# Four conditional layers on eight cores: stores of 64 partitions, a later layer 1 LoRA, 24 landing slots

**Profile.** One profiled execution on the slowest core, in us unless ns is written; L12 is line 12 of the kernel. 1 busy time (PEld: TensorE's weight loads), 2 busy tenths in 40 slices (PEclk: granted clock), 3 DMA queues, 4 the chain that ended last, 5 costly groups with the idle time before them and its releaser, 6 DMA issues.

```text
span 119.9 us, 1384 instructions; the slowest of 8 cores (112.0 to 119.9 us)
## 1 busy us (share of the span) xinstructions
PE 95.1 (79%) x538; PEld 70.0 (58%) x538; DVE 44.8 (37%) x71; ACT 35.3 (29%) x49; POOL 44.5 (37%) x51
## 2 busy tenths in 40 slices
PE   4697999899739919999999999999999999800000
PEld 4554888688427809999999999733333346400000
DVE  5252858466991077998790211011011111000000
ACT  4124555447640099695501110100101010200000
POOL 2014998899898463173303030335370000000000
PEclk9999999999975695999999999999999999997555
DMA  2989999989989999969999998369999981111110
GB/s 56 217 269 298 359 303 323 256 239 239 265 260 254 232 404 320 285 120 328 322 342 306 342 336 260 148 150 339 344 295 288 368 338 53 52 51 51 50 49 29
DMA packets 6656, 28.60 MB, mean 239 GB/s; under 512 B 866, under 2 KB 1242, under 8 KB 4730
## 3 DMA queue, kind: packets, MB, share of 16 engines
q0 software_dynamic: 2928, 17.89, 47.2%
q1 hardware_dynamic: 3722, 10.63, 30.4%
HBM read 27.45 MB, written 1.05 MB: 238 GB/s over the span
## 4 chain that ended last, share of the span: by engine, by line
PE 50%; POOL 16%; DMA 15%; ACT 3%; issue 3%; SPq 1%; POOLq 0%
PE psum L780 23%; PE psum L750 13%; DMA a_stage<-a,index_sb 8%; DMA raw<-wa 7%; POOL a_stage L331 7%; PE psum L754 6%; POOL raw L352 5%; PE psum L738 4%; POOL w_stage L331 2%; ACT upper L422 2%; PE psum L708 2%; POOL b_stage L331 1%; PE psum L766 1%; PE psum L765 1%; ACT a_split L428 1%
## 5 line engine op out<-in xcount | busy, mean ns | idle before, releaser
L331 POOL DMA_INDIRECT raw<-w,index_sb x17 | 17.1, 1008 | 30.6 <-PE psum L754 19.2
L780 PE MATMUL psum<-raw,x 128*64 128x512 f32 (+1 forms) x160 | 27.7, 507 | 0.0
L549 DVE TENSOR_TENSOR lower<-raw,upper 128x1024 fp32r<-128x1024 f32 x15 | 18.4, 1245 | 9.0 <-ACT upper L422 7.3
L780 PEld LDWEIGHTS psum<-raw,x 128*64 128x64 f32 x160 | 11.4, 137 | 16.0 <-issue 12.8
L422 ACT CAST upper<-raw 128x1024 fp32r<-128x1024 f32 x15 | 15.4, 1049 | 9.3 <-POOL raw L352 9.3
L620 DVE TENSOR_TENSOR raw<-raw,ident_plain 128x256 f32<-128x256 f32 x15 | 6.0, 423 | 30.8 <-DMA raw<-w,index_sb 30.8
L700 PE MATMUL psum<-upper,xs 128*128 128x512 f32 x56 | 15.2, 412 | 1.9 <-ACT upper L422 1.9
L352 POOL TENSOR_TENSOR raw<-raw,ident_plain 128x128 f32<-128x128 f32 x16 | 12.4, 780 | 11.1 <-DMA raw<-first 6.6
L700 PEld LDWEIGHTS psum<-upper,xs 128*128 128x128 f32 x56 | 10.8, 198 | 5.3 <-issue 3.0
L750 PE MATMUL psum<-x,upper 128*128 128x256 f32 x64 | 10.3, 284 | 0.0
L700 PE MATMUL psum<-lower,xs 128*128 128x512 f32 x28 | 8.7, 429 | 2.0 <-DVE lower L549 2.0
(11 more groups left out here) (65 smaller groups left out, 80.6 us busy)
## 6 DMA issues: line engine op xcount, KB each, us to landing
raw<-wa SPq DMA_DIRECT2D x15, 512.0 KB, 6.6
raw<-xt SPq DMA_DIRECT2D x3, 256.0 KB, 7.5
out<-raw SPq DMA_DIRECT2D x3, 256.0 KB
raw<-first SPq DMA_DIRECT2D x1, 555.5 KB, 4.8
raw<-w,index_sb POOLq DMA_INDIRECT x17, 11.6
raw<-first SPq DMA_DIRECT2D x1, 256.0 KB, 6.7
out<-raw SPq DMA_DIRECT2D x2, 128.0 KB
a_stage<-a,index_sb POOLq DMA_INDIRECT x8
```

The costliest lines, as they stand in the source:

```text
L331: return nc.gpsimd.indirect_dma_start(out=to, out_offset=None, in_=table, in_offset=bass.IndirectOffsetOnAxis(ap=index_sb[0:rows_in, colum ...
L549: nc.vector.tensor_tensor(split(chunk, LO), raw_chunk(chunk), split(chunk, HI), ALU.subtract).then_inc(w_lo, 1)
L780: op = nc.tensor.matmul(y2_ps(b, n)[h * ROWS:(h + 1) * ROWS], x2[:, k, b * ROWS:(b + 1) * ROWS], raw_chunk(chunk)[:, h * BANK + cols.start ...
```

**Old kernel.**

| what | us |
|---|---|
| median of 3 runs (121.32 to 122.2) | 121.66 |
| the profiled execution | 122.17 |
| its span, slowest core (core 3) | 119.9 |
| spans of the 8 cores | 112.0 to 119.9 |
| TensorE busy | 95.1 |
| VectorE busy | 44.8 |
| ScalarE busy | 35.3 |
| GpSimd busy | 44.5 |

**Reference program.**

```python
# layer 0 and 1: a shared weight W, a bias, and a LoRA pair chosen by id (rank 16)
x = x + (x @ W0.T + bias0 + scale[id0] * ((x @ A0[id0].T) @ B0[id0].T))
x = x + (x @ W1.T + bias1 + (x @ A1[id1].T) @ B1[id1].T)
# layer 2: a whole 1024 x 1024 matrix per batch, chosen by id
x = x + einsum('bsi,boi->bso', x, W2[id2])
# layer 3: a 64 x 64 matrix per batch that mixes the 64 rows
x = x + einsum('bct,bcd->bdt', x, W3[id3])
```

**Change tried.** It has four parts.

- A result is stored by two transfers of 64 partitions (one per half of the features) in place of one whose outermost dimension is that half. VectorE copies the last part out, and ScalarE's queue issues its second transfer. The results get a place of their own, over the space of `xs`, as does `x2`.
- Layer 1's `lora_a` (the split of the A rows) moves behind the mixing on ScalarE and VectorE.
- On both, layer 0's low values come ahead of or with `lora_b`, and weights 7 ahead of them; on GpSimd the gathers and folds are ordered anew (folds 6 to 8 ahead of the layer 1 gathers).
- 24 landing slots in place of 20 and 10 upper slots in place of 12; a layer 2 gather from the fourth pair on waits until the pair three before it has landed.

```diff
 CHUNKS = FIRST2 + B * KT
-SLOT_OF_PAIR = {0: FIRST2, 1: FIRST2 + 2, 2: 0, 3: None, 4: 2, 5: 4, 6: 6, 7: 8, 8: 10, 9: 12, 10: 14,
-                11: FIRST2, 12: FIRST2 + 2, 13: 0, 14: 2, 15: 4}
-FRONT = 3
-AFTER = {11: 0, 12: 1, 13: 2, 14: 4, 15: 5}
-RAWS, UPPERS = 20, 12
+SLOT_OF_PAIR = {0: FIRST2, 1: FIRST2 + 2, 2: FIRST2 + 4, 3: FIRST2 + 6, 4: 0, 5: 2, 6: 4, 7: 6, 8: None, 9: 8, 10: 10,
+                11: 12, 12: 14, 13: FIRST2, 14: FIRST2 + 2, 15: FIRST2 + 4}
+FRONT = 8
+AFTER = {13: 0, 14: 1, 15: 2}
+RAWS, UPPERS = 24, 10
 AHEAD = 3
+PAIRS_AHEAD = 3
 PAIRS_OF = KT // 2
 PAIRS2 = B * PAIRS_OF - 1
 SINGLES = (CHUNKS - 2, CHUNKS - 1)
...
         xs = sb("xs", [P, KT, 2, TOK], F32R)
-        x2 = sb("x2", [P, KT, TOK], F32)
+        xs_at = nc.sbuf_base - 8 * KT * TOK
+        x2 = nc.alloc_sbuf_tensor_at("x2", [P, KT, TOK], F32, offset=xs_at)
+        results = nc.alloc_sbuf_tensor_at("results", [P, B * BANK], F32, offset=xs_at + 4 * KT * TOK)
         x1 = sb("x1", [P, KT, 2, TOK], F32R)
...
         y0_done, left_rows, right_rows = sem("y0_done"), sem("left_rows"), sem("right_rows")
         mix_done, x1_hi, x1_lo = sem("mix_done"), sem("x1_hi"), sem("x1_lo")
         y1_done, x2_ready = sem("y1_done"), sem("x2_ready")
-        y2_done, out_ready, stored = sem("y2_done"), sem("out_ready"), sem("stored")
+        y2_done, out_ready, last_ready, stored = sem("y2_done"), sem("out_ready"), sem("last_ready"), sem("stored")
         PARTS = [[slice(0, BANK)]] * (B - 1) + [[slice(0, BANK // 2), slice(BANK // 2, BANK)]]
...
         def result(b, n):
-            return raw[:, b * BANK + PARTS[b][n].start:b * BANK + PARTS[b][n].stop]
+            return results[:, b * BANK + PARTS[b][n].start:b * BANK + PARTS[b][n].stop]
         def landed(chunk):
             if chunk < FIRST2:
...
                 used(eng, FIRST2 + 2 * AFTER[pair] + second)
             elif SLOT_OF_PAIR[pair] < FIRST2:
                 used(eng, SLOT_OF_PAIR[pair] + second)
+        LAST_PART = (B - 1, len(PARTS[B - 1]) - 1)
+        def out_ready_at(b, n):
+            return (last_ready, 1) if (b, n) == LAST_PART else (out_ready, parts_before(b) + n + 1)
+        def store(eng, b, n, h):
+            cols = PARTS[b][n]
+            eng.dma_start(out[b][:, h * BANK + cols.start:h * BANK + cols.stop],
+                          result(b, n)[h * ROWS:(h + 1) * ROWS]).then_inc(stored, 16)
         block = ctx.enter_context(nc.Block())
...
             load(*range(10, FIRST2))
             place_biases(1)
             for b in range(B):
-                for n, cols in enumerate(PARTS[b]):
-                    sp.wait_ge(out_ready, parts_before(b) + n + 1)
-                    sp.dma_start(out[b].rearrange("r (h n) -> h r n", h=2)[:, :, cols],
-                                 result(b, n)).then_inc(stored, 16)
-            sp.wait_ge(stored, 16 * parts_before(B))
+                for n in range(len(PARTS[b])):
+                    sp.wait_ge(*out_ready_at(b, n))
+                    store(sp, b, n, 0)
+                    if (b, n) != LAST_PART:
+                        store(sp, b, n, 1)
+            sp.wait_ge(stored, 16 * NB * parts_before(B))
         @block.gpsimd
         def _(pool):
...
             def load_w2(pair):
                 chunk = FIRST2 + 2 * pair
                 slot_free(pool, chunk + 1)
+                if pair >= PAIRS_AHEAD:
+                    pool.wait_ge(*landed(chunk - 2 * PAIRS_AHEAD))
                 gather(raw_chunk(chunk, 2), w2, IX_W2 + pair).then_inc(w2_in[pair], 16)
             def load_single(chunk):
...
             pool.wait_ge(index_ready, 1)
             fold(1)
             gather_a(0, 0)
+            gather_a(0, 1)
             fold(2)
-            gather_a(0, 1)
+            gather_a(0, 2)
             fold(3)
-            gather_a(0, 2)
+            gather_a(0, 3)
             fold(4)
-            gather_a(0, 3)
             gather_b(0)
+            gather_w3(0)
             fold(5)
-            gather_w3(0)
             gather_w3(1)
-            fold(6)
-            gather_a(1, 0)
-            gather_a(1, 1)
-            fold(7)
-            gather_a(1, 2)
-            gather_a(1, 3)
-            fold(8)
+            fold(6, 7, 8)
+            for b in range(B):
+                gather_a(1, b)
+                fold(9 + b)
             gather_b(1)
-            fold(9, 10)
-            fold(11, 12)
+            fold(13)
             load_w2(0)
-            fold(13)
+            fold(14)
             load_w2(1)
-            fold(14)
+            fold(15)
             load_w2(2)
-            fold(15)
             for pair in range(3, PAIRS2):
                 load_w2(pair)
             for chunk in SINGLES:
...
             def move_out(b):
                 for n in range(len(PARTS[b])):
-                    act.wait_ge(y2_done, parts_before(b) + n + 1)
-                    nc.scalar.copy(result(b, n), y2_ps(b, n)).then_inc(out_ready, 1)
+                    if (b, n) != LAST_PART:
+                        act.wait_ge(y2_done, parts_before(b) + n + 1)
+                        nc.scalar.copy(result(b, n), y2_ps(b, n)).then_inc(out_ready, 1)
             take_x(0)
             act.wait_ge(folded, 1)
...
             weights(5)
             bias_upper()
             lora_a(0)
-            weights(6)
+            weights(6, 7)
+            move_low(0)
             lora_b(0)
-            move_low(0)
-            weights(7)
             low_again(0)
-            weights(8)
-            lora_a(1)
-            weights(9, 10)
+            weights(8, 9)
             take_rows(0)
-            weights(11)
+            weights(10)
             take_sums()
             take_rows(1)
             take_x1(0, 0)
             take_x1(0, 1)
             take_x1(1, 0)
             take_x1(1, 1)
-            weights(12, 13, 14)
+            lora_a(1)
+            weights(11, 12)
             lora_b(1)
             move_low(1)
-            weights(15)
             low_again(1)
+            weights(13, 14, 15)
             for n in range(4):
                 take_x2(n)
             for b in range(B):
                 move_out(b)
+            act.wait_ge(*out_ready_at(*LAST_PART))
+            store(act, *LAST_PART, 1)
         @block.vector
         def _(dve):
...
             weights(5)
             bias_lower()
             lora_a(0)
-            weights(6)
+            weights(6, 7)
+            take_low(0)
             lora_b(0)
             mix_matrices()
-            take_low(0)
-            weights(7, 8)
-            lora_a(1)
-            weights(9, 10)
-            weights(11)
+            weights(8, 9, 10)
             take_sums()
             take_rows()
             take_x1(0, 0)
             take_x1(0, 1)
             take_x1(1, 0)
             take_x1(1, 1)
-            weights(12, 13, 14)
+            lora_a(1)
+            weights(11, 12)
             lora_b(1)
             take_low(1)
-            weights(15)
+            weights(13, 14, 15)
             fold_w2(*range(PAIRS2))
             for chunk in SINGLES:
                 fold_single(chunk)
+            dve.wait_ge(y2_done, parts_before(B))
+            nc.vector.tensor_copy(result(*LAST_PART), y2_ps(*LAST_PART)).then_inc(last_ready, 1)
         @block.tensor
         def _(pe):
```

**Effect.** Change in run time: -12.2%.

| what | before | after |
|---|---|---|
| median | 121.63 us | 106.8 us (106.58 to 107.4, 4 runs) |
| ratio to before | | 0.878, 95% interval 0.873 to 0.883 |
| the profile's span, slowest core | 119.9 us | 105.1 us |
| last matmul to the end of the span | 15.3 us | 3.7 us |
| layer 2 starts, slowest core (median of 8) | 76.9 us (72.7) | 68.9 us (67.5) |

The 14.8 us between the two spans are 11.6 us of tail and 3.2 us of an earlier last matmul.

A forecast was written before the change was run, and what follows sets the result against it. The prediction took the result stores to bind the kernel's end, not the arithmetic. From 121.7 us it took 11.5 for the stores' tail and 3.5 for waits in the middle, giving 106.7 us, range 103.5 to 110.0.

The forecast's parts named there:

- second term: Middle of the kernel: ScalarE's and TensorE's waits before layer 2 mostly come back, a gain of 3.5 us.
- the main reason that it gave: End of the kernel: result stores bind, not arithmetic; no engine works in the last 15 us, about 11.5 of which go.
- The reading: Old stores at the end: share 0.13 is two of sixteen DMA engines, each half (h) going to one engine.
- The store term: End of the kernel: 64-partition stores use all sixteen engines, leaving a tail of about 3.5 us; 11.5 us gained.
- The middle term: Middle of the kernel: most of TensorE's 4.6 us of waits comes back, less some new waits; 3.5 us gained.
- once TensorE comes earlier, the last load may bind: End of layer 2: the last load may become the limit, its fold starting 3.3 us before TensorE's end; no cost given.
- More landing slots should let it come earlier too: Layer 2's gathers: more landing slots should bring the last load earlier; no separate size given.
- The way to a slower kernel: Halved stores still on two engines, and three-gather limit with later first gathers starves layer 2 by 2 us or more: 123.5 us; slower 0.02.

**Why the prediction was right, and where its second term was off.**

The prediction said 106.7 us and the kernel took 106.8, for the main reason that it gave. That the sum came within 0.1 us is in part luck: in the middle of the kernel it left out a gain (TensorE's clock) and a loss (waits in layer 2), and these nearly cancelled.

**The main cause is the stores, as predicted.** With only the stores cut into two transfers of 64 partitions the kernel took 108.1 us against 119.7 beside it, 11.6 of a gain of about 14.8 us. With only the stores put back in the new kernel it took 116.7 us. The reading was that a DMA share of 0.13 is two of sixteen engines and that the outermost dimension of 2 causes it. It was tested by a single transfer of the same 128 partitions with 128 as outermost dimension on both sides: 107.6 us. The shape decides, not the count or the size of the transfers. The packet records show the engines too: each old store ended in 2 packets of 4 bytes, each store of either new form in 16. The Trainium skill, in "DMA: Bandwidth & Descriptors", section "Why a DMA increments its semaphore by 16 and not by 1", says the number of engines of such a transfer is the largest up to 16 that divides the slowest dimension of both sides. The traces agree: 2 on one side and 128 on the other give the share 0.13, about 2/16, at 51 GB/s.

**How the tail arises was only half told.** The prediction said that 1.05 MB at 51 GB/s takes 20 us and that the queue would not build up with all engines. It did not say why the queue was still full at 105 us, when the first store was issued at 84.6. In the 8 us from 84 to 92 us the gathers held 99.6% of the DMA engines' time and the stores moved 0.02 MB. When the last gathered data landed, 0.16 of 1.05 MB had been stored; in the new kernel it was 0.79 MB. So the results began to drain in earnest only near 99 us, and the remaining 0.9 MB took the 20 us to the end. With the old store put back in the new kernel it was the same: most gathers over at 96 us, end at 115.6. The Trainium skill, on the same page "DMA: Bandwidth & Descriptors", section "Queues, rings and completion order", says that an engine goes round the queues that have work, packet by packet. The traces here do not show even turns: in those 8 us there are 11 packet records of the stores on two engines, 5.5 each, and 340 of the gathers on sixteen, some 21 each, though a record need not be a packet in the page's sense. Why two engines gave the stores so little is left open; that sixteen gave them enough is shown by the single transfer of 128 rows, 0.26 MB in the same window.

**The store term was sized rightly: 11.5 us forecast, 11.6 us measured.** The tail behind the last matmul went from 15.3 us to 4.3 with the cut stores alone (11.0 us) and to 3.7 in the kernel after (11.6 us). No run shows where the last 0.6 us come from: the same stores with the new order and the old slots left a tail of 4.3 us.

**The middle term was somewhat too large: 3.5 us forecast, 2 to 3 us measured.** It said that TensorE's waits for a lower weight part and ahead of the mixing, 4.6 us together, would mostly come back, less some new waits. With the old store put back 3.0 us of the gain were left; TensorE's last matmul ends 3.2 us earlier on the slowest core and 1.9 us by the median of the cores. The waits themselves went as forecast: both are gone, and one new wait of 1.6 us ahead of the B rows has come on the slowest core. By the median of the cores TensorE's gaps of over 0.3 us between 28 us and layer 2 fell from 3.7 to 0.8 us.

What failed is that this comes back at the end. At layer 2's start 5.1 us had come back by the median of the cores (72.7 to 67.5), and 7.9 us on the slowest. That is more than the waits, and the clock, which the prediction left out, can explain the rest: seven of eight cores of the kernel before ran for 3.4 to 10.3 us of the middle at 1.2 GHz, none of the new kernel did. 3.4 us at half the clock are at most 1.7 us, by an estimate that takes TensorE as busy all through. But at the last matmul only 1.9 of the 5.1 us were left, and this is the step that the sum had wrong. Layer 2 used to run through in 27.7 us, and now takes 29.9 to 32.5 us: 2.7 us of it are waits for gathers on the slowest core, 1.0 to 3.4 us on the others. On the slowest core alone the clock also fell in layer 2, to 0.88 and 0.69 in the windows of 4 us from 92 to 100 us, after a wait of 1.95 us. The prediction named this limit ("once TensorE comes earlier, the last load may bind") and gave it no price. With 2 MB less to gather, and the second chunk of four pairs replaced by the first, layer 2 ran through in 27.7 us again on all cores and the kernel took 102.2 us.

**"More landing slots should let it come earlier too" failed as a gain.** With the old order of work the slots, with the limit of three gathers in flight, did bring the last gathered data earlier, 94.6 us against 96.6 by the median of the cores, but layer 2 ended no earlier (100.1 against 99.9 us). With the new order the 20 old slots did as well as the 24: 105.1 us, a ratio of 0.889 beside 0.878, which the interval does not tell apart, and the last data at 95.1 us against 96.7. With either set of slots the DMA engines are already busy 98% to 100% of the time from 60 to 92 us on the slowest core, so an earlier place to land brings no earlier data. The way to a slower kernel that the prediction named, the limit of three gathers in flight starving layer 2, came true only in small part: layer 2 does wait for gathers, but without that limit, with the old slots, it still waited 0.4 to 2.8 us and took 28.8 to 31.2 us.

**What to carry to other kernels.**

When the DMA share sits flat at a few sixteenths (0.13 here) and the rate with it (51 GB/s), look at the outermost dimension of the transfer on both sides, and reshape the view or split the transfer so that it is large on both; 64 and 128 both gave the full width here. Do this for stores that run beside heavy loads above all: on two engines they didn't merely go slowly, they nearly stood still until the loads ended, and most of the queue landed behind the last result. A gain in the middle of a kernel is worth only what the next limit leaves of it; here DMA engines that were already 98% busy took back 3 of 5 us.

**What was unexpected of the hardware.**

A queue that used two DMA engines got 0.02 MB through in 8 us beside a gather queue that held 99.6% of the engines' time; alone it made 51 GB/s, which would have been 0.4 MB. And the granted clock of TensorE fell to 0.71 in a stretch in which it was still busy 7.2 of 10 us. In the new kernel, whose order of work closes gaps of 2 to 3 us there, no core fell in that stretch; but one core with such a gap of 2.6 us kept the full clock, so the length of the gap alone does not decide it.
